# A depthwise convolution in split fp32r: one contiguous copy of the input for each unit position

**Profile.** How to read it: one execution, slowest core, us unless ns; L and a number is a source line. 1 busy time by engine, 2 the same in 40 slices (tenths; PEclk the granted TensorE clock), 3 DMA queues, 4 the chain that set the end, 5 groups by cost and what they waited for, 6 DMA issues and landing times.

```text
span 2963.5 us, 104414 instructions
## 1 busy us (share of the span) xinstructions
PE 2905.0 (98%) x45200; PEld 2057.9 (69%) x45200; DVE 2359.3 (80%) x4186; ACT 1388.2 (47%) x3106; POOL 1413.6 (48%) x1038
## 2 busy tenths in 40 slices
PE   7999999999999999999999999999999999999986
PEld 6977777777767777777777777777777777777741
DVE  5678888887878878888888888888788787887876
ACT  4555445444444454454454544544544444445420
POOL 4655455454454454454544544545445445455420
PEclk9999999999999999999999999999999999999976
DMA  4379999999999999999999999999999999999989
GB/s 141 122 219 286 277 285 286 279 283 280 285 282 278 286 280 281 280 286 283 280 286 277 284 285 277 285 278 283 283 283 283 281 284 279 283 283 281 282 238 326
DMA packets 122095, 809.13 MB, mean 273 GB/s; under 512 B 21568, under 2 KB 23616, under 8 KB 23616
## 3 DMA queue, kind: packets, MB, share of 16 engines
q1 hardware_dynamic: 121984, 808.05, 91.1%
HBM read 538.22 MB, written 269.75 MB: 273 GB/s over the span
## 4 chain that ended last, share of the span: by engine, by line
PE 95%; DMA 3%; SPq 1%; DVE 0%; ACT 0%; issue 0%; DVEq 0%; ACTq 0%
PE ps_conv L581 77%; PE ps_mix L599 15%; PE ps_mix L581 2%; DMA out_dram<-xres 1%; DMA out_dram<-xin 1%; DMA xin<-in_x_dram 0%; DMA box_scratch<-Y 0%; SPq L233 0%; DMA xres<-in_x_dram 0%; DVE xres L440 0%; SPq L249 0%; PE ps_mix L617 0%; SPq L240 0%; PE ps_mix L622 0%; PE ps_mix L613 0%
## 5 line engine op out<-in xcount | busy, mean ns | idle before, releaser
L305 POOL TENSOR_TENSOR lo<-xT,hi 128x1088 fp32r<-128x1088 f32 (+1 forms) x512 | 1149.6, 2272 | 503.8 <-PE ps_conv L581 488.1
L329 ACT ACTIVATE hi<-xT 128x1088 fp32r<-128x1088 f32 (+1 forms) x512 | 543.0, 1092 | 1234.0 <-DVE xT L422 1226.4
L581 PE MATMUL ps_conv<-hi,whi 32*128 32x512 f32 x11904 | 816.7, 418 | 6.8 <-ACT hi L329 5.7
L581 PEld LDWEIGHTS ps_conv<-hi,whi 32*128 32x128 f32 x11904 | 587.6, 186 | 308.4 <-ACT Y L346 193.5
L581 PE MATMUL ps_conv<-hi,wlo 32*128 32x512 f32 x11904 | 796.0, 408 | 0.0
L581 PE MATMUL ps_conv<-lo,whi 32*128 32x512 f32 x11904 | 791.0, 408 | 0.0
L581 PEld LDWEIGHTS ps_conv<-lo,whi 32*128 32x128 f32 x11904 | 620.7, 186 | 124.8
L440 DVE SCALAR_TENSOR_TENSOR xres<-ps_mix,ob,xres 128x1024 f32<-128x1024 f32 x496 | 614.0, 1280 | 116.8 <-PE ps_mix L599 106.3
L581 PEld LDWEIGHTS ps_conv<-hi,wlo 32*128 32x128 f32 x11904 | 611.4, 186 | 128.2
L313 POOL TENSOR_TENSOR wlo<-boxes,whi 128x160 fp32r<-128x160 f32 x512 | 259.9, 528 | 923.2 <-PE ps_conv L581 817.9
L496 DVE TENSOR_SCALAR Y<-ps_conv,cbias 128x512 f32<-128x512 f32 x496 | 349.8, 747 | 403.6 <-PE ps_conv L581 403.6
(11 more groups left out here) (67 smaller groups left out, 335.1 us busy)
## 6 DMA issues: line engine op xcount, KB each, us to landing
xin<-in_x_dram SPq DMA_DIRECT2D x256, 1024.0 KB, 5.2
xres<-in_x_dram SPq DMA_DIRECT2D x496, 512.0 KB, 7.3
out_dram<-xres SPq DMA_DIRECT2D x496, 512.0 KB, 5.7
xin<-in_x_dram SPq DMA_DIRECT2D x16, 512.0 KB, 8.9
out_dram<-xin SPq DMA_DIRECT2D x16, 512.0 KB, 9.2
box_scratch<-Y SPq DMA_DIRECT2D x1, 1280.0 KB, 8.1
boxes<-box_scratch SPq DMA_DIRECT2D x16, 80.0 KB, 1.9
Y<-in_L_conv_b_dram SPq DMA_DIRECT2D x3, 0.2 KB
```

What stands on the lines that cost most here:

```text
L305: nc.gpsimd.tensor_tensor(lo[:, G * a:G * z, 0:KW], xT[:, G * a:G * z], hi[:, G * a:G * z, 0:KW].bitcast(f32), ALU.subtract).then_inc(lo_d ...
L329: nc.scalar.activation(hi[:, G * a:G * z, 0:KW], xT[:, G * a:G * z], ACT.Copy).then_inc(hi_done, 1)
L581: last = mm(bank(c, par, mix), taps(w, c, par, r, s), windows(src, c, r, s), start=(k == 0), stop=(k == LAST))
```

**Starting point.**

| what | value |
|---|---|
| median of three runs | 2968.43 us |
| profiled execution, its own time | 2965.29 us |
| its span in the profile | 2963.5 us |
| TensorE matmuls busy | 2905.0 us, 98% |
| VectorE busy | 2359.3 us, 80% |
| GpSimd busy | 1413.6 us, 48% |
| ScalarE busy | 1388.2 us, 47% |
| DMA | 809.13 MB, 273 GB/s over the span |

**Computes.**

```python
xm = _dwconv(x, w7, b7, 3) + _dwconv(x, w5, b5, 2) + _dwconv(x, w3, b3, 1)
y = jnp.mean(xm, axis=(2, 3))
y = jax.nn.relu(y @ fc1_w.T + fc1_b)
y = jax.nn.sigmoid(y @ fc2_w.T + fc2_b)
x_se = xm * y[:, :, None, None]
out = jnp.einsum('nchw,oc->nohw', x_se, w1x1[:, :, 0, 0]) + b1x1[None, :, None, None]
return out + x
```

**Patch.**

`hi` and `lo` now hold three copies, one for each unit position s = 0, 1, 2 of a window, with the elements in the order in which a matmul streams them; a copy gathers its units from `xT` by a strided read. The pads behind each run are gone: where a window reaches over an edge (r = -1 and r = 2), the matmul streams 496 columns into a part of the bank instead of 512. The outputs lie as (k j) in the bank instead of (j k). The slots run in another order, and the waits for `hi_done` and `lo_done` are by copy. VectorE transposes even units first and odd units second, in another order with the staging of the mix, and the copies of the edges move from VectorE to ScalarE. The two tap tables become one tensor.

```diff
-    PARTS = ((0, 17), (17, 33))
     EDGE = RW * 8
     G = 2
-    SL = KW + 1
-    SUB = 20 * CW
+    SHIFTS = (0, 2, 1)
+    SET = G * KW * JW
+    SUB = 15 * CW
     TAB = 3 * SUB
+    TABS = 3 * TAB + 5 * CW
...
-        xT = sb("xT", [P, U * G, KW])
-        hi = sb("hi", [P, U * G, SL], f32r)
-        lo = sb("lo", [P, U * G, SL], f32r)
+        xT = sb("xT", [P, G * U * KW])
+        hi = sb("hi", [P, 3, SET], f32r)
+        lo = sb("lo", [P, 3, SET], f32r)
         boxes = sb("boxes", [P, NQ, BOX])
-        whi = sb("whi", [P, 2, TAB], f32r)
-        wlo = sb("wlo", [P, TAB], f32r)
+        tabs = sb("tabs", [P, TABS], f32r)
...
+        def units(s):
+            return bass.AP(xT, s * KW, [[G * U * KW, P], [U * KW, G], [1, KW], [2 * KW, JW]])
+        def copy_of(tile, s):
+            return tile[:, s].rearrange("p (g k j) -> p g k j", g=G, j=JW)
...
-        def middle(tab, size, off):
-            return bass.AP(tab, off + 2 * SUB + 5 * CW, [[size, P], [1, BOX]])
-        def sides(tab, size, off):
-            return bass.AP(tab, off + 5 * CW + CW // 2, [[size, P], [SUB - CW // 2, 2], [CW, BR], [1, CW // 2]])
+        def middle(off):
+            return bass.AP(tabs, off + 2 * SUB + 5 * CW, [[TABS, P], [1, BOX]])
+        def sides(off):
+            return bass.AP(tabs, off + 5 * CW + CW // 2, [[TABS, P], [SUB - CW // 2, 2], [CW, BR], [1, CW // 2]])
...
             def x_lo(t):
 
                 need(pool, conv_done, 4 * t)
-                for h, (a, z) in enumerate(PARTS):
-                    pool.wait_ge(hi_done, 2 * t + h + 1)
-                    nc.gpsimd.tensor_tensor(lo[:, G * a:G * z, 0:KW], xT[:, G * a:G * z],
-                                            hi[:, G * a:G * z, 0:KW].bitcast(f32), ALU.subtract
-                                            ).then_inc(lo_done, 1)
+                pool.wait_ge(hi_done, 3 * t + 1)
+                nc.gpsimd.tensor_tensor(copy_of(lo, 0), units(0), copy_of(hi, 0).bitcast(f32), ALU.subtract
+                                        ).then_inc(lo_done, 1)
+                pool.wait_ge(hi_done, 3 * t + 2)
+                nc.gpsimd.tensor_tensor(copy_of(lo, 2), units(2), copy_of(hi, 2).bitcast(f32), ALU.subtract
+                                        ).then_inc(lo_done, 1)
+                pool.wait_ge(hi_done, 3 * t + 3)
+                nc.gpsimd.tensor_tensor(copy_of(lo, 1), units(1), copy_of(hi, 1).bitcast(f32), ALU.subtract
+                                        ).then_inc(lo_done, 1)
...
+            def x_edges(t):
+                act.wait_ge(x_loaded[t % 2], 16 * (t // 2) + 16)
+                need(act, tin_done, 6 * t - 2)
+                for e, to, at, size in ((0, PAD, 0, 8 - PAD), (1, 0, W - PAD, PAD)):
+                    nc.scalar.activation(edges[:, e, :, to:to + size], xin[:, t % 2, :, at:at + size], ACT.Copy
+                                         ).then_inc(edge_done, 1)
+            def x_hi(t, shifts):
 
                 need(act, hi_used, t)
-                for h, (a, z) in enumerate(PARTS):
-                    act.wait_ge(tin_done, 6 * t + 2 * h + 4)
-                    nc.scalar.activation(hi[:, G * a:G * z, 0:KW], xT[:, G * a:G * z], ACT.Copy
-                                         ).then_inc(hi_done, 1)
+                for s in shifts:
+                    act.wait_ge(tin_done, 6 * t + (6 if s == 1 else 4))
+                    nc.scalar.activation(copy_of(hi, s), units(s), ACT.Copy).then_inc(hi_done, 1)
...
+            x_edges(0)
+            x_hi(0, SHIFTS)
+            x_edges(1)
             w_hi(0)
-            x_hi(0)
             act.wait_ge(small_copied, 6)
             for t in range(NT):
                 if t >= NQ and t % NQ == 0:
                     gates(t // NQ)
                 if t + 1 < NT:
                     w_hi(t + 1)
-                    x_hi(t + 1)
+                    x_hi(t + 1, SHIFTS[:2])
                 evacuate(t)
+                if t + 1 < NT:
+                    x_hi(t + 1, SHIFTS[2:])
+                if t + 2 < NT:
+                    x_edges(t + 2)
+                sums_of_two(t)
...
             def x_in(t, h):
                 if h == 0:
                     dve.wait_ge(x_loaded[t % 2], 16 * (t // 2) + 16)
-                need(dve, lo_done, 2 * t + h - 1)
-                a, z = PARTS[h]
-                if h == 0:
-                    need(dve, tin_done, 6 * t)
-                    for e, to, at, size in ((0, PAD, 0, 8 - PAD), (1, 0, W - PAD, PAD)):
-                        nc.vector.tensor_copy(edges[:, e, :, to:to + size], xin[:, t % 2, :, at:at + size]
-                                              ).then_inc(edge_done, 1)
-                a, z = max(a, 1), min(z, U - 1)
+                need(dve, lo_done, 3 * t - 1 + h if t else 0)
+                u, count = (2, 15) if h == 0 else (1, 16)
                 for g in range(G):
-                    src = bass.AP(xin, t % 2 * RW * W + g * 4 * W + 8 * a - PAD,
-                                  [[2 * RW * W, P], [8, z - a], [W, 4], [1, 8]])
-                    dst = bass.AP(xT, (a * G + g) * KW, [[U * G * KW, P], [G * KW, z - a], [1, KW]])
+                    src = bass.AP(xin, t % 2 * RW * W + g * 4 * W + 8 * u - PAD,
+                                  [[2 * RW * W, P], [16, count], [W, 4], [1, 8]])
+                    dst = bass.AP(xT, (g * U + u) * KW, [[G * U * KW, P], [2 * KW, count], [1, KW]])
                     nc.vector.transpose(dst, src).then_inc(tin_done, 1)
                 if h == 0:
 
-                    need(dve, lo_done, 2 * t)
                     dve.wait_ge(edge_done, 2 * t + 2)
                     for g in range(G):
                         src = bass.AP(edges, g * 4 * 8, [[2 * EDGE, P], [EDGE, 2], [8, 4], [1, 8]])
-                        dst = bass.AP(xT, g * KW, [[U * G * KW, P], [(U - 1) * G * KW, 2], [1, KW]])
+                        dst = bass.AP(xT, g * U * KW, [[G * U * KW, P], [(U - 1) * KW, 2], [1, KW]])
...
-                    src = bank(c, t % 2, n > 0).rearrange("p (j k) -> p k j", k=KW)
+                    src = bank(c, t % 2, n > 0).rearrange("p (k j) -> p k j", k=KW)
...
-                elif u >= 0:
-                    for h in range(2):
+                for h in range(2):
+                    if t + 1 < NT:
+                        x_in(t + 1, h)
+                    if u >= 0 and not head:
                         for b in range(2):
                             z_in(u, b, h, None)
-                if t + 1 < NT:
-                    x_in(t + 1, 0)
-                    x_in(t + 1, 1)
...
-            units = [(r, s) for r in (0, 1, -1, 2) for s in range(3)]
-            slots = [(w, src, r, s) for w, src in ((whi, hi), (wlo, hi), (whi, lo)) for r, s in units]
+            slots = [(lower, hi, r, s) for lower in (False, True) for s in SHIFTS for r in (0, 1, -1, 2)]
+            slots += [(False, lo, r, s) for s in SHIFTS for r in (-1, 2, 0, 1)]
             LAST = 35
-            PER = U * G * SL
-            def taps(w, c, par, r, s):
-                a = PLACE[s] * SUB + (8 - 4 * r) * CW
-                tab = wlo[32 * c:32 * c + 32] if w is wlo else whi[32 * c:32 * c + 32, par]
-                return tab[:, a:a + P]
+            RUN = KW * JW
+            INNER = RUN - JW
+            def taps(lower, c, par, r, s):
+                a = (2 if lower else par) * TAB + PLACE[s] * SUB + (8 - 4 * r) * CW
+                return tabs[32 * c:32 * c + 32, a:a + P]
 
             def windows(src, c, r, s):
-                first = 2 * s * SL + (KW, 0, SL, 1)[r + 1]
-                return bass.AP(src, 32 * c * PER + first, [[PER, 32], [4 * SL, JW], [1, KW]])
+                a, n = {0: (0, RUN), 1: (RUN, RUN), -1: (RUN, INNER), 2: (JW, INNER)}[r]
+                return src[32 * c:32 * c + 32, s, a:a + n]
+            def outputs(c, par, mix, r):
+                to = bank(c, par, mix)
+                return to[:, JW:RUN] if r == -1 else to[:, 0:INNER] if r == 2 else to
 
             def conv_slots(t, par, mix, a, b):
                 for k in range(a, b):
-                    w, src, r, s = slots[k]
+                    lower, src, r, s = slots[k]
                     if k == 0:
-                        pe.wait_ge(hi_done, 2 * t + 2)
                         pe.wait_ge(whi_done, 2 * t + 2)
+                    if k in (0, 4, 8):
+                        pe.wait_ge(hi_done, 3 * t + k // 4 + 1)
                     if k == 12:
                         pe.wait_ge(wlo_done, 2 * t + 2)
-                    if k == 24:
-                        pe.wait_ge(lo_done, 2 * t + 2)
+                    if k in (24, 28, 32):
+                        pe.wait_ge(lo_done, 3 * t + (k - 20) // 4)
                     for c in range(NC):
                         if k == 0 and c < 2:
                             need(pe, evac_done, 2 * t - 1 + c if mix else 2 * t - 3 + c)
                         if k == 0 and c >= 2:
                             need(pe, vec_evac, 2 * t - 3 + c if mix else 2 * t - 5 + c)
```

(41 more changed lines are left out.)

**After the run.** The edit cost 6.6% of the run time.

| | before | after |
|---|---|---|
| median of four runs | 2968.41 us | 3162.03 us (3156.07 to 3166.9) |
| profiled span | 2963.5 us | 3162.0 us |
| ratio after/before | | 1.0656, 95% interval 1.0643 to 1.0668 |
| first image, 16 steps | 146.8 us | 200.2 us |
| ordinary step with a mix | 11.1 us | 11.4 to 11.5 us |

The last three rows are distances between VectorE's evictions in the two timelines. They hold all of the loss of 194 us: 53 in the first image, about 0.38 us in each of 225 ordinary steps (85), and about 4 us at each of 14 later turns (56).

The account below looks back on a forecast made before the run. TensorE set the pace at 11.06 us a step; the change would allow 10.0, but the DMA bounds it at 10.4. Gains of 158 us over 240 steps plus 18 in the first 16 give 2968 - 176 = 2790 us, range 2670 to 2985.

Parts of the forecast that it names:

- The TensorE term: Convolution on TensorE: contiguous windows, half the slots at 496 columns, cut a slot from 254 to 225 ns, convolution to 8.1 us.
- The step that failed: Third copy on ScalarE: 1.1 us plus the edge copies, off the path if strided reads cost it nothing.
- GpSimd's term: GpSimd's three subtractions instead of two: 7.7 us a step at today's price; at an estimated 2.6 us each, barely fitting.
- strongest way to the other side: GpSimd's strided copies at 3.4 us each need 11.3 us a step; kernel about 3020 us; slower had chance 0.19.
- The DMA wall: DMA, busy 0.94 of the steady stretch: at today's rate no step under 10.4 us, taken as the forecast step.
- Steps outside the steady stretch: First 16 steps, which have no mix: about 1.1 us gained in each, 18 us in all.

**Why the prediction was wrong.**

The forecast was 2790 us, in a range of 2670 to 2985; measured were 3162.03 us, against 2968.41 before. The main cause of the measured outcome: the rounding copies on ScalarE now gather their source from `xT` (step of 64 elements), and a gathered copy of 1024 elements takes 2.08 us instead of 1.06. Two of them can start only when slot 23 of the convolution's 36 has released the rounded operand, 2.7 us before the convolution ends, and they stand ahead of ScalarE's evictions. So the eviction starts 1.2 us late, the next convolution starts late, and ScalarE and TensorE form a loop of 11.4 us, where a step took 11.06. With ScalarE's reads made packed, and GpSimd still gathering, the kernel took 2947.65 us instead of 3162.03.

- **The TensorE term** (a slot from 254 to 225 ns, since one contiguous run replaces 16 short ones) was right in its mechanism. With one run of 512 for each window in the otherwise untouched kernel before, it took 2819.43 us instead of 2966.61. Slots in mid-convolution went from 248 to 232 ns, and to 220 ns in the changed kernel, half of whose slots stream 496 columns. Its size was a little off: I divided the whole convolution of 9.15 us by 36, with its start and drain in it. In the run where no copy was gathered an ordinary step took 10.35 us, which leaves 8.4 us for the convolution, not 8.1.
- **The step that failed** was that ScalarE's copies stay "off the path if strided reads cost it nothing", with 1.1 us for the third. The condition carried the whole forecast, no row showed such a read from this memory, and it got no price. The row behind the 1.1 us was of a packed read: 1.06 us became 2.08, for each of three copies. The slack was there to be counted: from slot 23 to the end of the convolution are twelve slots, 2.7 us; two packed copies (2.1) fit and two gathered ones (4.1) do not.
- **GpSimd's term** was mis-sized as well. The forecast had 2.6 us for a gathered subtraction ("still fit, barely"), and its strongest way to the other side had 3.4 us, with the kernel at about 3020 us. It measured 2.9 to 3.0 us gathered and 2.4 packed. With GpSimd's reads alone packed the kernel took 3170.87 us, no better, so that way named the wrong engine. It was the second wall, though: three of 3.0 us do not fit. Once ScalarE was relieved, packing GpSimd's reads took another 144 us off, to 2804.11. So even if strided reads had cost ScalarE nothing, the time would have been near 2950 us, not 2790.
- **The copies themselves** (three instead of two on each engine) cost little: with all of them packed the kernel took 2804.11 us against 2966.61 before the change, and an ordinary step 10.35 us. Only outside the ordinary steps their number shows: in the first image the third packed copy held TensorE back 1.1 us a step. The rival that ScalarE is simply too busy fell as well: with 0.5 us less work in each of its two sum passes, ordinary steps stayed at 11.4 us.
- **The DMA wall** (no step under 10.4 us): the packed variant ran steps of 10.3 to 10.4 us with a DMA share of 0.98, and TensorE was busy for 199.14 of 200 us, so the number fitted. But TensorE's own mix and convolution fill this step, and the DMA was not shown to hold it. That the packed variant's 2804 us lie near the forecast 2790 is in that part luck.
- **Steps outside the steady stretch** gave more than half of the loss. The first 16 steps had been forecast as gains of 1.1 us each, and the steps at the turn of an image as gains of 0.66 like all others. In the first image no mix covers the late copies: the second one stalls slot 4 by 0.9 us and the third one slot 8 by 2.5, and 16 steps took 200.2 us instead of 146.8. At a turn TensorE waits 2.0 us for ScalarE's sums, and the step takes 16.2 to 17.6 us instead of 12.5. After some of these pauses the granted clock was at the lower level, 1.2 GHz, for part of the time (0.67 and 0.72 on average over 5 and 6 us). Cutting the third copy to 16 elements brought these parts to 169 us and 12.9 us (3043.3 us in all) and left ordinary steps at 11.3. The forecast gain in the first image did not come even with all copies packed: 150.3 us.

The Trainium skill bears on the failed step. "SBUF — State Buffer", section "Door 1: The DMA port swizzle", says that consecutive accesses within 16 bytes run at full bandwidth and that each access to a new line pays. The trace agrees for ScalarE: 1.06 us packed, 2.08 us at a step of 256 bytes, 2.10 us at 128. A second page of the Trainium skill, "GPSIMD Engine Reference", section 7 "Performance pitfalls for Q7 kernels", gives 50% more per element for reads with a step above 8 bytes, in kernels written for GpSimd's own cores. Here the engine ran a ready-made subtraction with one of two sources gathered, and it was 24% more (2.41 to 2.99 us), so the measurement decides.

**What to carry to other kernels.**

A layout that helps one engine is paid for by whoever has to make it: give a gathered read its own price, and if no row of the profile has one, work the forecast out at double the packed price as well. Then put the new duration into the window that it must fit (here 2.7 us between the release of a buffer and the next eviction), for an engine at 76% of the span can still close the loop. When the timeline shows a loop, count which members run one after another: the third copy ran beside eight slots, and taking it away gave an ordinary step 0.2 us and not 2.

**What the hardware showed that I had not expected.**

- ScalarE's copy of 128x1024 float32 from SBUF takes 1056 ns packed and 2104 ns gathered at a step of 32 elements, 2077 at 64. Its eviction from PSUM, 128x512, hardly depends on the order of the read: 729 ns before at a step of 32 elements, 718 ns after, contiguous.
- GpSimd's subtraction of 1024 elements took 2.22 us in the kernel before, 2.41 us packed in the variants of the changed one, and 2.99 us gathered; why the packed one rose was not tried.
- Four concurrent matmuls of 512 columns cost 232 ns when each moving operand is one run, and 248 when it is 16 runs of 32 with pads between them; whether it is the breaks or the odd offset of some runs was not separated.
- Of two equal pauses of 2.5 us before equal work, one was followed by a mean granted clock of 0.67 over 5.2 us and the other by 1.00: what decides it no run here shows.
